# Cross-attention product and 3-bit feed-forward layer: the half chunks of the first product in another order

## What was changed

Halves of the first product are worked in the order chunk 0 and chunk 1 with row tiles 0 to 3, then chunk 0 and chunk 1 with row tiles 4 to 7, then chunks 2 to 7 as before. Half 1 (chunk 1, tiles 0 to 3) is worked by quarters of ctx over all four banks. The first two loads of x are cut in halves; their statistics are mixed with the small arithmetic on the parameters. Chunk 1's ctx is loaded ahead of row tiles 4 to 7. For row tiles 1 to 3 the right half of the transposed tile is copied by VectorE. The second batch's row tiles are prepared beside halves 4 to 7 (they were beside 2 to 5), and the weights' first chunk beside halves 8 to 13, with two units each in halves 8 and 9.

```diff
-WPREP = 3
+WPREP = 4
+UNITS_AT = {8: (0, 1), 9: (2, 3), 10: (4,), 11: (5,), 12: (6,), 13: (7,)}
+HALVES = [(0, 0), (1, 0), (0, 1), (1, 1)] + [(s, j) for s in range(2, B * NC) for j in range(2)]
...
+                left = 0
+                if m < 2:
+                    left = D // 2
+                    sp.dma_start(x_in[:, m, 0:left], x_rows[m * P:(m + 1) * P, 0:left]).then_inc(x_left[m], 16)
+                sp.dma_start(x_in[:, m % 4, left:D], x_rows[m * P:(m + 1) * P, left:D]).then_inc(x_loaded[m % 4], 16)
...
+            for v in range(4, 8):
+                first_ctx(v, (v + 2) % 4)
+            for m in range(4, 8):
+                first_x(m)
...
-            act.wait_ge(drv_ready, 1)
+            act.wait_ge(inv_ready, 2)
             round_ctx(0, 0)
             round_x(0, 0, None)
             round_ctx(0, 1)
             round_x(0, 1, None)
             transposed_x(0, 0, 0)
-            transposed_x(0, 1, 0)
+            round_ctx(1, 0)
+            transposed_left(1)
             round_x(1, 0, None)
-            round_ctx(1, 0)
+            round_ctx(1, 1)
+            transposed_left(2)
+            act.wait_ge(drv_ready, 1)
+            shift_rows(0)
             round_x(1, 1, None)
-            round_ctx(1, 1)
-            shift_rows(0)
-            transposed_x(1, 0, 0)
-            transposed_x(1, 1, 0)
+            transposed_left(3)
             spread_shift(0)
 
-            round_x(2, 0, 4)
-            round_x(2, 1, 4)
+            ctx_unit(4, 8)
+            ctx_unit(5, 9)
+            ctx_unit(6, 10)
+            round_x(2, 0, None)
+            ctx_unit(7, 11)
+            round_x(2, 1, None)
             transposed_x(2, 0, 0)
-            ctx_unit(4)
-            round_x(3, 0, 5)
+            shift_rows(1)
+            act.wait_ge(x_rounded, 6)
+            load_x(4, 0)
+            load_x(4, 1)
             transposed_x(2, 1, 0)
-            round_x(3, 1, 5)
-            ctx_unit(5)
+            spread_shift(1)
+            round_x(3, 0, None)
+            round_x(3, 1, None)
             transposed_x(3, 0, 0)
-            ctx_unit(6)
             transposed_x(3, 1, 0)
-            ctx_unit(7)
+            act.wait_ge(x_rounded, 8)
+            load_x(5, 0)
+            load_x(5, 1)
+            ctx_unit(8, 12)
+            ctx_unit(9, 13)
+            ctx_unit(10)
             round_x(4, 0, 6)
+            ctx_unit(11)
             round_x(4, 1, 6)
-            for s in range(1, B * NC - 1):
...
+            def transposed_right(m):
+                dve.wait_ge(u1T_done, m * 2 + 2)
+                nc.vector.tensor_copy(u1T_rows(0, m, 1), tp[1][:, :]).then_inc(u1T_low, 1)
...
+            x_partial(0, 1, range(0, 2))
+            x_partial(0, 1, range(2, 4))
+            dve.wait_ge(inv_ready, 2)
+            x_scale(0)
             dve.wait_ge(drv_ready, 1)
-
-
-            x_partial(0, 0)
-            x_partial(0, 1)
-            x_scale(0)
             dve.wait_ge(const_set, 3)
             nc.vector.tensor_reduce(out=low_rows, in_=ident_f[:, :].rearrange("p (g k) -> p g k", k=COLS)[:, :, COPIES:COLS],
                                     axis=AX.XY, op=ALU.add).then_inc(low_rows_ready, 1)
             take_ctx(0, 0, 0, 0)
             take_x(0, 0)
-            x_partial(1, 0)
+            x_partial(1, 0, range(0, 2))
             take_ctx(0, 1, 0, 1)
+            x_partial(1, 0, range(2, 4))
             take_x(0, 1)
             x_partial(1, 1)
             x_scale(1)
+            take_ctx(1, 0, 0, 2)
+            transposed_right(1)
             take_x(1, 0)
-            take_ctx(1, 0, 0, 2)
+            take_ctx(1, 1, 0, 3)
+            transposed_right(2)
+            shift_low(0)
+            take_x(1, 1)
+            transposed_right(3)
+            take_ctx(2, 0, 1, 0)
+            finish_x1(0, 0, 0)
             x_partial(2, 0)
-            take_x(1, 1)
-            take_ctx(1, 1, 0, 3)
+            finish_x1(0, 1, 0)
+            take_ctx(2, 1, 1, 1)
             x_partial(2, 1)
+            finish_x1(0, 2, 0)
             x_scale(2)
-            for s in range(B * NC):
+            take_ctx(3, 0, 1, 2)
+            finish_x1(0, 3, 0)
+            take_x(2, 0)
+            take_ctx(3, 1, 1, 3)
+            x_partial(3, 0)
+            take_x(2, 1)
+            shift_low(1)
+            x_partial(3, 1)
+            finish_x1(1, 0, 1)
+            finish_x1(1, 1, 1)
+            finish_x1(1, 2, 1)
+            finish_x1(1, 3, 1)
+            x_scale(3)
+            take_x(3, 0)
+            take_x(3, 1)
+            finish_x1(2, 0, 0)
+            x_partial(4, 0)
+            finish_x1(2, 1, 0)
+            x_partial(4, 1)
+            finish_x1(2, 2, 0)
+            x_scale(4)
+            finish_x1(2, 3, 0)
+            take_ctx(4, 0, 2, 0)
+            take_ctx(4, 1, 2, 1)
+            x_partial(5, 0)
+            finish_x1(3, 0, 1)
+            take_ctx(5, 0, 2, 2)
+            take_x(4, 0)
+            x_partial(5, 1)
+            finish_x1(3, 1, 1)
+            take_ctx(5, 1, 2, 3)
+            take_x(4, 1)
+            finish_x1(3, 2, 1)
+            finish_x1(3, 3, 1)
+            row_sums(0)
+            dve.wait_ge(normsall_loaded, 16)
+            nc.vector.tensor_reduce(out=amax, in_=norms_all, axis=AX.X, op=ALU.max,
+                                    apply_absolute_value=True).then_inc(amax_ready, 1)
+            for s in range(2, B * NC):
...
+                        units = UNITS_AT[h]
+                        if len(units) > 1:
+                            weights_unit(units[0], 0, units[0] // 4)
+                            weights_low(units[0], 0, units[0] * 2, wf)
+                        weights_unit(units[-1], 0, units[-1] // 4)
                         finish_x1(h, 3, s)
-                        weights_low(n, 0, n * 2, wf)
+                        weights_low(units[-1], 0, units[-1] * 2, wf)
                         if s == B * NC - 2 and j == 0:
...
+                if q == 3:
+                    transpose_x(1, 0)
                 pe.wait_ge(u2_ready, q + 1)
                 sum_slices(0, q, q + 1)
                 for i in range(2):
                     if q == 0:
                         pe.wait_ge(u1T_ready, 2 * i + 2)
+                        if i == 1:
+                            pe.wait_ge(u1T_low, 1)
                     slices1(i, 0, i, range(4 * q, 4 * q + 4))
-            for a in range(2):
-                transpose_x(1, a)
+            sum_rows(0, 0)
+            product1(0, 2, 0, 0)
+            transpose_x(1, 1)
             spread_columns(0)
-            for i in range(2):
-                sum_rows(0, i)
-            for i in range(2):
-                product1(0, 2 + i, 0, 0)
-                transpose_x(2, i)
-            for i in range(I):
-                product1(1, i, 0, 1)
-                if i < 2:
-                    transpose_x(3, i)
-            for s in range(1, B * NC):
+            sum_rows(0, 1)
+            product1(0, 3, 0, 0)
+
+            for q in range(4):
+                pe.wait_ge(u2_ready, 4 + q + 1)
+                sum_slices(1, q, q + 1)
+                for i in range(I):
+                    if q == 0:
+                        pe.wait_ge(tile_done, i + 1)
+                    slices1(i, 1, i, range(4 * q, 4 * q + 4))
+                    if (q, i) in ((2, I - 1), (3, 2)):
+                        transpose_x(2, q - 2)
+            spread_columns(1)
+            for h, (s, j) in enumerate(HALVES[2:4], start=2):
+                for i in range(I):
+                    if h == 2 and i < 2:
+                        transpose_x(3, i)
+                    product1(h, i, s, j)
+            for s in range(2, B * NC):
```

More of the change, by code:

```diff
@@ L159, in build @@
         ctx_loaded = [sem(f"ctx_loaded{j}") for j in range(4)]
+        x_left = [sem(f"x_left{m}") for m in range(2)]
         x_loaded = [sem(f"x_loaded{j}") for j in range(4)]
@@ L170, in build @@
         gmax_ready = sem("gmax_ready")
+        inv_ready = sem("inv_ready")
         drv_link = sem("drv_link")
@@ L191, in build @@
         u1T_ready = sem("u1T_ready")
+        u1T_low = sem("u1T_low")
         rowsum_done = sem("rowsum_done")
@@ L223, in store_x1 @@
             def store_x1(h, i):
-                s, j = h // 2, h % 2
+                s, j = HALVES[h]
                 n, c = RT * (s // NC) + I * j + i, s % NC
@@ L407, in _, with ctx_slot @@
         def _(act):
+            def ctx_slot(v):
+                return (v + 2) % 4 if v < 12 else 2 + v % 2
             def load_ctx(v):
                 b, c, q = v // 16, v // 4 % NC, v % 4
-                load_ctx_at(2 + v % 2, b * D + q * 4 * P, c * N)
+                load_ctx_at(ctx_slot(v), b * D + q * 4 * P, c * N)
             def load_ctx_at(slot, row, col):
@@ L422, in round_ctx @@
                 v = vp * 2 + a
[L423 to L429, removed]
+                slot = ctx_slot(v)
+                act.wait_ge(ctx_loaded[slot], 16 * (v // 4 + 1) if v < 12 else 16 * (vp - 2))
+                if v > 0:
```

(177 more changed lines are left out.)

10 lines of the change are left out of this document (1 added, 9 removed).

## What the kernel has to compute

```python
def fake_quant(x, scale, zp):
    q = jnp.clip(jnp.round(x / s + z), 0, 255)
    return (q - z) * s
# x: (2, 1024, 2048), ctx_4096: (2, 2048, 2048), float32
x = x + matmul(fake_quant(layernorm(x), s1, z1), fake_quant(ctx_4096, s2, z2))
w = block_dequantize_3bit(weight_q3, weight_norm).reshape(2048, 2048)
x = x + (einsum('bsi,oi->bso', layernorm(x), w) + bias)
```

## The kernel as it stood

| | us |
|---|---|
| median of 3 runs | 974.8 (974.65 to 975.17) |
| the profiled execution: time, span | 973.67, 971.6 |
| TensorE products busy | 930.2 |
| VectorE busy | 516.2 |
| ScalarE busy | 246.8 |
| first product's matmuls (L1064) busy | 230.6 |
| second product's matmuls (L1097 to L1099) busy, each | 388.1 |

### Its profile

One profiled execution on the slowest core, in us unless ns is written; L12 is line 12 of the kernel. 1 busy time (PEld: TensorE's weight loads), 2 busy tenths in 40 slices (PEclk: granted clock), 3 DMA queues, 4 the chain that ended last, 5 costly groups with the idle time before them and its releaser, 6 DMA issues.

```text
span 971.6 us, 11799 instructions
## 1 busy us (share of the span) xinstructions
PE 930.2 (96%) x4856; PEld 433.9 (45%) x4856; DVE 516.2 (53%) x938; ACT 246.8 (25%) x166; POOL 126.5 (13%) x146
## 2 busy tenths in 40 slices
PE   0699999999999999999999999999999999999998
PEld 0355454444444444444444444444444444444443
DVE  5787945567888986937444633515235152431111
ACT  3787775332553221201111101101010110100000
POOL 0000000262000000024323213030220302000000
PEclk9999999999999999999999999999999999999999
DMA  8898867899569531247786846555455653433110
GB/s 312 312 319 301 287 209 245 298 405 341 192 145 175 141 87 44 66 144 209 202 225 194 220 139 166 146 174 133 148 158 144 191 133 120 96 68 77 49 43 32
DMA packets 129689, 172.27 MB, mean 177 GB/s; under 512 B 76145, under 2 KB 78193, under 8 KB 123377
## 3 DMA queue, kind: packets, MB, share of 16 engines
q1 hardware_dynamic: 41136, 85.74, 28.5%
q10 hardware_dynamic: 81216, 52.43, 20.5%
q0 software_dynamic: 7296, 33.56, 9.5%
HBM read 104.60 MB, written 50.33 MB: 159 GB/s over the span
## 4 chain that ended last, share of the span: by engine, by line
PE 85%; DMA 6%; ACT 4%; DVE 3%; issue 2%; ACTq 0%; SPq 0%; DVEq 0%
PE acc L1098 23%; PE acc L1099 23%; PE acc L1097 23%; PE acc L1064 15%; DMA yT<-in_ctx 5%; ACT full L431 2%; ACT full L439 1%; DVE bn_x L647 1%; DMA W<-in_x 1%; ACT W L449 1%; PE psC L1057 1%; PE tpB L1034 0%; PE tpA L1034 0%; PE psC L1041 0%; PE psC L1078 0%
## 5 line engine op out<-in xcount | busy, mean ns | idle before, releaser
L1097 PE MATMUL acc<-W,yT 128*128 128x512 f16 x1024 | 388.1, 379 | 0.0
L1098 PE MATMUL acc<-W,yT 128*128 128x512 f16 x1024 | 388.1, 379 | 0.0
L1099 PE MATMUL acc<-W,yT 128*128 128x512 f16 x1024 | 388.1, 379 | 0.0
L1064 PE MATMUL acc<-W 128*128 128x512 f16 x1024 | 230.6, 383 | 0.0
L969 DVE SCALAR_TENSOR_TENSOR resid<-acc,drv,resid 128x512 f32<-128x512 f32 x64 | 48.1, 752 | 308.0 <-PE acc L1099 307.2
L1099 PEld LDWEIGHTS acc<-W,yT 128*128 128x128 f16 x1024 | 100.2, 98 | 120.8
L1097 PEld LDWEIGHTS acc<-W,yT 128*128 128x128 f16 x1024 | 100.2, 98 | 120.6
L1098 PEld LDWEIGHTS acc<-W,yT 128*128 128x128 f16 x1024 | 100.2, 98 | 120.6
L1064 PEld LDWEIGHTS acc<-W 128*128 128x128 f16 x1024 | 98.8, 98 | 119.6 <-issue 6.2
L431 ACT ACTIVATE full<-yT,par,drv 128x2048 int16<-128x2048 f32 x32 | 66.9, 2089 | 29.5 <-DMA yT<-in_ctx 23.3
L499 ACT ACTIVATE rows<-full,small 128x2048 f16<-128x2048 f32 x6 | 23.2, 3866 | 189.2 <-DMA yT<-rows 139.8
(11 more groups left out here) (131 smaller groups left out, 580.8 us busy)
## 6 DMA issues: line engine op xcount, KB each, us to landing
yT<-in_ctx ACTq DMA_DIRECT2D x26, 1024.0 KB, 7.3
x_scratch<-resid SPq DMA_DIRECT2D x64, 256.0 KB, 5.7
resid<-x_scratch SPq DMA_DIRECT2D x64, 256.0 KB, 4.1
out<-resid SPq DMA_DIRECT2D x64, 256.0 KB, 2.5
W<-in_x SPq DMA_DIRECT2D x8, 1024.0 KB, 9.5
W<-in_x ACTq DMA_DIRECT2D x8, 1024.0 KB, 7.8
yT<-in_ctx SPq DMA_DIRECT2D x6, 1024.0 KB, 13.6
full<-x_scratch SPq DMA_DIRECT2D x6, 1024.0 KB, 7.3
```

What stands on the lines that cost most here:

```text
L1064: last = nc.tensor.matmul(acc[i][:, :], u1T_rows(s // NC, r, None)[:, t * P:(t + 1) * P], u2[:, s % 2, t, :], start=(t == 0), stop=(t == T ...
L1097: nc.tensor.matmul(acc[bank][:, :], yh, wh, start=(t == 0), stop=False)
L1098: nc.tensor.matmul(acc[bank][:, :], yh, wl, start=False, stop=False)
L1099: last = nc.tensor.matmul(acc[bank][:, :], yl, wh, start=False, stop=(t == T - 1))
```

## On the chip

The kernel now needs 2.8% more time.

The changed kernel took 1003.13 us (median of 4 runs, 999.10 to 1004.26) against 974.72 us before: ratio 1.0285, 95% interval 1.027 to 1.0301. That is 28.4 us slower; 983 was forecast.

The account below looks back on a forecast made before the run. TensorE, busy 930.2 of 971.6 us, was taken to set the end. Terms: 9 + 11 + 1 - 10.5 - 2 = 8.5 us slower than 974.72, so 983 us, range 975 to 989.

Parts of the forecast that it names:

- the two gaps: TensorE's new waits: 9 us for freed banks in half 1, 11 us idle before half 2.
- the gain at the start: Reordered start: about 1 us, then about 5 us with half 0 ending near 50; with 4.6 us of copy waits, 10.5 gained.
- the clock: After the two gaps in halves 1 and 2, a slower TensorE clock may add 1 us.
- the doubled weight units: Weight units doubled up in chunk 4 find VectorE half idle; no cost was put in the sum.
- 12.5 us of gains: 10.5 us from the start and vanished copy waits, and 2 us hidden in chunks 2 to 7.
- The wait for banks in half 1: First quarter needs all four banks; VectorE takes about 12.7 us between finishes, TensorE fills 3.5: costs 9 us.
- The gap before half 2: Row tile 6's transpose needs the fourth scale chain, standing behind half 1's four finishes: 11 us of idle TensorE.
- the 4.6 us of waits for ScalarE's copies: Waits of TensorE's later transposes for copies by ScalarE; claimed to go, as part of the 10.5 us gained.
- Chunks 2 to 7: Bound by TensorE but for some 3.5 us of ctx load waits around 200 to 246 us, which can hide 2 us.

Follow-up runs that it names:

- the three moves together: Changed kernel with tiles 6 and 7's scales before half 1's finishes, tiles 4 and 5's statistics before half 0's, second-batch transposes behind products 0 and 2: 985.1 us.

## Review

### Why the prediction was wrong

The direction, slower, was right, and so were the two gaps that it rested on; the size was not: 8.5 us forecast, 28.4 measured (1003.1 against 974.7 us). Three terms failed: the gain at the start, the clock, and the doubled weight units, which stood at nothing.

**The main cause.** TensorE is made to wait by VectorE, which works in the order of its program and has work that can wait standing ahead of work that TensorE needs: statistics and a scale chain between the finishes that free the banks of half 1; the scale chain of row tiles 6 and 7 behind all finishes of half 1; two weight units in a row ahead of a chunk's column shift (ScalarE stood 8.3 us for the second unit before it copied the sums that the shift is made from). TensorE idles 19.6 us more than before, and the clock falls at each of these places, which makes the same instructions 11.0 us longer (busy 941.2 against 930.2). With the statistics put ahead of the finishes and the scale chain behind them the kernel took 992.2 us, 10.9 less; with the scale chain of row tiles 6 and 7 put ahead of half 1's finishes 993.3, 9.8 less; with both, and the transposes of the second batch set apart, 985.1, 18.0 less. The doubled units, put into the kernel before without the rest of the change, cost 5.3 us (979.8 against 974.4).

**The sum.** Forecast were 20 us of new gaps, 1 us of slow clock and 12.5 us of gains. TensorE's time shows 16.9 us of gaps at the two places, 11.0 us of slow clock, 7.1 us more of waits for the column shift (9.6 against 2.5), and a gain of only 4.3 us in all its other waits: 7.3 us of waits for ctx and 1.9 us of small ones went, but the first transpose began 0.8 us later, and 2.9 us of waits for VectorE's copies and 1.2 more for ScalarE's came. The idle terms make 19.7 us, for the 19.6 that TensorE idles more.

**The wait for banks in half 1: forecast 9 us.** Right: the trace shows 6.9 us of waits and the slow clock behind them, 10.9 us together by the run with the statistics ahead of the finishes.

**The gap before half 2: forecast 11 us.** Right: 10.0 us in the trace. The run with the scale chain ahead of half 1's finishes was 9.8 us faster, of which 6.3 us are this gap (3.8 were left) and 2.6 us TensorE's shorter busy time.

**The gain of the start: forecast 10.5 us.** This step failed. Half 0 ended near 53.9 us, not 50; before it was 55.7. So 1.8 us were won instead of about 6. The halved first loads brought nothing: the first statistics began at 10.14 us, when the left half had landed, against 9.96 us before with the whole tile, and the first transpose at 22.08 us, against 21.27. The VectorE copy of row tile 1, behind a scale chain, made TensorE wait 2.6 us, where the forecast had a gain only. And the 4.6 us of waits for ScalarE's copies did not go: they became 5.8 us, as the two transposes of halves 4 and 6 now followed with one product less between them (with these set apart 3.6 us of the waits went, and the kernel took 999.8 us, which is not told apart from 1003.1).

**The clock: forecast 1 us.** This term had no row behind it, and it was the one furthest off: TensorE's busy time rose by 11.0 us. The kernel before already showed the effect: behind a wait of 1.66 us, at 66 us, its granted clock was 0.50 from 70 to 72 us. In the changed kernel it was 0.50 of full speed in windows at each of the three places, and sixteen matmuls took 5.05 us after the gap of 10 us, against 3.45 at full clock. The Trainium skill, TensorE: Matmul & The Clock Gate, Part 1, says that the engine has just two clocks and falls to 1.2 GHz when it idles. The trace agrees: 0.50 is the value of every short window inside the slow stretches. Here it fell within the second of two gaps, of 1.6 and 2.7 us with a burst of 1.0 us between them: it was 1.00 from 57.0 to 58.5 us and 0.50 from 60.0 us on.

**Chunks 2 to 7: forecast 2 us won back from waits for ctx, nothing for the doubled units.** The waits for ctx went, but of the 3.5 us that the forecast saw near 200 to 246 us only 2.1 were for ctx; 1.4 were for a column shift. And from chunk 4 on 8.8 us were lost: 6.1 us by longer waits (9.6 at chunk 5, against 2.1 and 1.4 before), and some 2.4 us by the clock, an estimate from eleven matmuls that took 4.90 us behind that wait. VectorE was read as "half idle" from its mean busy share, but the second unit beside chunk 4's second half stands where the next chunk's shift waits for it, and its operations are stretched beside GpSimd's adds: its two of 128x512 took 1.31 and 1.48 us, for a median of 0.42 us, and the one of 128x1024 took 3.80 us for 1.22. A like operation, at 212 us, took 2.70 us for 0.42. The Trainium skill, SBUF — State Buffer, "SBUF: two separate sides", says that VectorE and GpSimd share a pair of ports that one holds for a whole instruction. The trace agrees: the 2.70 us one began 0.09 us after two adds on GpSimd, which took 2.49 us in all, and ended 0.3 us behind them. It is less plain for the 3.80 us one, which by the trace began 0.23 us ahead of two adds of 2.48 us.

**What stays open.** The order of halves by itself is not priced: with the three moves together chunk 4 still began 3.0 us later than before, but gaps of 2.9 and 3.6 us were left between halves 1 and 2. How much of the 8.8 us behind chunk 4 is the doubles alone in the changed kernel isn't settled: moving them to other halves gave 1006.5 and 1001.8 us, with waits for ctx in place of the long one for the shift. That the DMA engines, with a busy share of 1.0 in most of that stretch, held the ctx back is likely and not tried by itself. In the 5.3 us that the doubles cost the kernel before, the later place of two units and VectorE's written-out loop are contained. The stretching by GpSimd was read from the trace and not tried by itself.

### What to carry to other kernels

When TensorE's work is reordered so that it needs several banks or a new operand at once, write down for each hand-over what VectorE's program has ahead of the releasing instruction; its mean busy share (52% here) says nothing about that. Price an idle gap of TensorE at its length and the slow clock behind it: here 6.9 us of gaps removed gave 10.9 us. Gains of moves on one in-order engine need not add: 24.0 us singly were 18.0 us together, and though noise could make much of that difference, the trace shows a new wait of 2.9 us that none of the moves had alone.

### What the runs showed of the hardware that was not expected

- In half 1 the clock fell to 0.50 within the second of two gaps of only 1.60 and 2.66 us with a burst of 1.04 us between them, and stayed low over a third of 2.62 us. It was 1.00 in the window of 54 to 57 us, 0.50 from 60 to 69 us, and 1.00 from 72 us on.
- One wait of 1.78 us can be enough, and need not be: behind the one that ended at 136.6 us the clock was 0.51 from 138 to 141 us, behind an equal one that ended at 173.1 us it stayed at 1.00 to 180 us.
- Beside two GpSimd adds of 2.49 us in all a VectorE operation on SBUF, 0.42 us in the median, took 2.70 us.
- With the doubled units beside later halves a ctx load of 1 MB, 7.5 us in the median from issue to landing, took 25.5 us where the DMA engines were full (share 1.0 from 210 to 250 us).
